# Constant products on TensorE in its waits, and the graph's last products reordered

**Trace summary.** The page is one execution under the profiler, slowest core; times in us unless marked ns, Lnnn a source line. Parts: engine busy times, 40 slices in busy tenths (PEclk is TensorE's granted clock), DMA queues, the critical chain, the costliest instruction groups (busy, mean ns, idle before and its releaser), DMA issues.

```text
span 1297.7 us, 58644 instructions
## 1 busy us (share of the span) xinstructions
PE 1090.0 (84%) x26129; PEld 769.1 (59%) x26129; DVE 945.9 (73%) x2016; ACT 673.9 (52%) x1289; POOL 458.2 (35%) x496
## 2 busy tenths in 40 slices
PE   3999978788777767888899588888899999789796
PEld 1444434566565656777778344468667774388453
DVE  4679791588787768887988575477778775767794
ACT  0353102355444545667677202455587775657781
POOL 0175632487368625863434086300011110000110
PEclk9999998799889989999999988889999999899897
DMA  9030220101010101010000465348700005878480
GB/s 381 7 130 1 87 77 2 43 15 42 1 49 16 41 4 49 16 59 17 0 0 1 184 219 216 149 165 333 282 2 1 2 2 218 320 269 335 188 309 19
DMA packets 22758, 137.88 MB, mean 106 GB/s; under 512 B 4784, under 2 KB 9776, under 8 KB 15488
## 3 DMA queue, kind: packets, MB, share of 16 engines
q1 hardware_dynamic: 17328, 127.58, 26.5%
q0 software_dynamic: 5328, 8.95, 2.1%
HBM read 130.72 MB, written 5.80 MB: 105 GB/s over the span
## 4 chain that ended last, share of the span: by engine, by line
PE 47%; DVE 20%; issue 11%; POOL 9%; ACT 6%; DMA 6%; DVEq 0%; POOLq 0%; ACTq 0%
PE ps_s L784 6%; DMA ring<-in_wstream 5%; POOL sorted_d L484 4%; DVE ring L1875 3%; PE ps_pt L794 3%; PE ps_s L1139 3%; PE ps_pt L806 3%; POOL arena L519 3%; PE ps_vh L1183 2%; PE ps_o L1183 2%; DVE arena L1697 2%; PE ps_pt L1169 2%; PE ps_vh L649 2%; DVE rsum L1801 2%; PE ps_o L649 2%
## 5 line engine op out<-in xcount | busy, mean ns | idle before, releaser
L1326 ACT ACTIVATE arena<-ps_s 128x512 f32<-128x512 f32 x264 | 152.9, 594 | 54.2 <-PE ps_s L784 52.9
L784 PE MATMUL ps_s<-wph,arena 64*30 64x64 f16 (+1 forms) x11264 | 163.3, 208 | 14.7 <-issue 13.7
L784 PEld LDWEIGHTS ps_s<-wph,arena 64*30 64x30 f16 x11264 | 137.4, 94 | 45.2 <-issue 41.8
L1875 DVE SCALAR_TENSOR_TENSOR ring<-ring,keysT 128x1024 f16<-128x1024 f32 x108 | 128.2, 1246 | 43.9 <-ACT keysT L1393 43.7
L484 POOL DMA_INDIRECT sorted_d<-arena,rowidx x128 | 127.8, 999 | 33.6 <-issue 31.9
L519 POOL TENSOR_TENSOR arena<-ring 128x480 f16<-128x480 f32 (+1 forms) x88 | 91.2, 1058 | 89.9 <-DVE arena L1807 89.7
L1393 ACT ACTIVATE keysT<-ring 128x1024 f16<-128x1024 f32 x108 | 105.1, 1048 | 31.6 <-DMA ring<-in_wstream 31.6
L519 POOL TENSOR_TENSOR arena<-arena 128x480 f16<-128x480 f32 (+1 forms) x88 | 89.7, 1041 | 82.4 <-DVE arena L1807 77.7
L794 PE MATMUL ps_pt<-ident,arena 128*128 128x128 f32 x352 | 61.0, 300 | 42.8 <-DVE arena L1807 22.7
L1346 ACT COPY arena<-ps_pt 128x256 f32<-128x256 f32 (+1 forms) x88 | 42.1, 479 | 91.8 <-PE ps_pt L806 91.7
L1801 DVE TENSOR_REDUCE rsum<-arena 128x16 f32<-128x480 f32 x88 | 57.0, 648 | 39.1 <-ACT arena L1333 39.0
(11 more groups left out here) (415 smaller groups left out, 2634.7 us busy)
## 6 DMA issues: line engine op xcount, KB each, us to landing
ring<-in_wstream SPq DMA_DIRECT2D x50, 2048.0 KB, 8.5
ring<-in_wstream SPq DMA_DIRECT2D x4, 1024.0 KB, 7.6
arena<-keys_d POOLq DMA_DIRECT2D x2, 2048.0 KB, 9.4
arena<-feat_d SPq DMA_DIRECT2D x10, 256.0 KB, 3.7
ring<-feat_d SPq DMA_DIRECT2D x10, 256.0 KB, 5.2
vals<-in_wstream SPq DMA_DIRECT2D x1, 2048.0 KB, 19.2
arena<-in_wstream SPq DMA_DIRECT2D x1, 2048.0 KB, 24.8
sorted_d<-arena,rowidx POOLq DMA_INDIRECT x128, 2.2
```

Source lines behind the costliest of these rows:

```text
L784: mm = nc.tensor.matmul(bank[32 * qd:32 * qd + TROWS, jj * O:(jj + 1) * O], xt[q, par, k, TROWS * a:TROWS * (a + 1)], wph[layer][q, k, hl, :],
L1326: nc.scalar.activation(y_sb[:, u % 2, 512 * i:512 * i + 512], y_bank[i % 2], ACT.Copy, scale=1.0 / WSCALE)\
L1875: V.scalar_tensor_tensor(low[:, q], raw[:, q], WSCALE, high[:, q], ALU.mult, ALU.subtract)\
```

**Old kernel.**

| what | value |
|---|---|
| time, median of 3 runs | 1303.39 us (1299.07 to 1303.96) |
| the profiled execution: its own time, its span | 1299.52 us, 1297.7 us |
| mean granted TensorE clock of that execution | 0.945 of full speed |
| TensorE (PE) busy | 1090.0 us (84%) |
| VectorE (DVE) busy | 945.9 us (73%) |
| ScalarE (ACT) busy | 673.9 us (52%) |
| TensorE's waits for the normalised tokens (6 waits) | 26.7 us, the longest 9.8 us |
| TensorE's wait for the routing | 3.0 us |

**Computes.**

```python
# graph stage (the part that the change touches is its end)
f3 = jnp.concatenate([feats, feats1, feats2], axis=1)      # 64 + 64 + 128 channels, 1024 points, 2 batches
h3 = jnp.einsum('oc,bcn->bon', W_conv3, f3)
x  = x + _lrelu(_instance_norm(h3, (2,)))
# five residual stages, each behind a layer norm; x is (2, 64, 1024)
x = x + _L0_attn_ref(_layernorm(x), ...)
x = x + _L0_ffn_ref(_layernorm(x), ...)
x = x + _L1_xattn_ref(_layernorm(x), ctx_4096, ...)
x = x + _L1_attn_ref(_layernorm(x), ...)
x = x + _L1_ffn_ref(_layernorm(x), ...)
# the last one: router product, softmax, top 8 of 64, w_dense @ expert_bias
```

**Modification.**

`fill` issues float16 products of a constant (the identity's bits, 128x128 by 128x256) into a PSUM bank whose content is not read. It is called ahead of each of the five waits for normalised tokens (72, 20, 25, 51 and 20 products) and of the wait for the routing (19). At the graph's close the `g01` products of both batches are issued ahead of the wait for `f2`, and the semaphore `h3_ps` counts each half of the columns (4 instead of 2), so that VectorE's statistics of the first half wait for that half alone.

```diff
+FILLS = (72, 20, 25, 51, 20, 19)
...
-            sp.wait_ge(S["h3_ps"], B)
+            sp.wait_ge(S["h3_ps"], 2 * B)
...
+            ident16 = ident[:].bitcast(F16)
+            def fill(bank, n):
+                for _ in range(n):
+                    nc.tensor.matmul(bank[:, 0:2 * P], ident16[:, 0:P], ident16, start=True, stop=True)
...
+            pe.wait_ge(S["hrow_ev"], ALL)
+            pe.wait_ge(S["pt_ev"], ALL)
+            for b in range(B):
+                pe.wait_ge(g01_in[b], 32)
+                for h in range(2):
+                    nc.tensor.matmul(ps_pt[64 * b:64 * b + 64, h, :], wconv3[:, 0, :], g01[b][:, 512 * h:512 * h + 512],
+                                     start=True, stop=False, skip_group_check=True)
             for b in range(B):
                 pe.wait_ge(S["feat_ready"], B + b + 1)
-                pe.wait_ge(S["hrow_ev"], ALL)
-                pe.wait_ge(g01_in[b], 32)
-                pe.wait_ge(S["pt_ev"], ALL)
                 for h in range(2):
-                    cols = slice(512 * h, 512 * h + 512)
-                    nc.tensor.matmul(ps_pt[64 * b:64 * b + 64, h, :], wconv3[:, 0, :], g01[b][:, cols], start=True, stop=False)
-                    mm = nc.tensor.matmul(ps_pt[64 * b:64 * b + 64, h, :], wconv3[:, 1, :], f2[b][:, cols], start=False, stop=True)
-                mm.then_inc(S["h3_ps"], 1)
+                    nc.tensor.matmul(ps_pt[64 * b:64 * b + 64, h, :], wconv3[:, 1, :], f2[b][:, 512 * h:512 * h + 512],
+                                     start=False, stop=True, skip_group_check=True).then_inc(S["h3_ps"], 1)
...
             def transpose_tokens(n):
+                fill(ps_s[:, 0, 0], FILLS[n])
...
             small_product("route", wroute, 64)
+            fill(ps_s[:, 0, 0], FILLS[5])
             pe.wait_ge(S["route_ready"], 1)
...
-            dve.wait_ge(S["h3_ps"], B)
             for h in range(2):
+                dve.wait_ge(S["h3_ps"], B + 1 + h)
                 link(V.bn_stats(bstat[:, h, :], ps_pt[:, h]))
```

**Effect.** Run time went down by 1.1%.

The kernel took 1286.96 us (median of 4 runs, 1286.26 to 1287.22) against 1301.23 us before (4 runs, 1297.45 to 1303.96): ratio 0.9891, 95% interval 0.9861 to 0.9922. A second measurement gave 1287.47 us against 1300.44 us, ratio 0.9903 (0.9881 to 0.9924). So it became 13 to 14 us faster, inside the predicted range, near its lower end.

A forecast was written before the change was run, and what follows sets the result against it. It took one chain (product, VectorE layer norm, transposes, next product) as the bound where the change acts, with TensorE at half clock behind norms; 2.4 + 0.6 + 2.6 + 3.0 + 3.0 = 11.6 us gave 1292 us, range 1286 to 1298.

The forecast's parts named there:

- The close: At the graph's close, fewer products before the last batch's statistics and overlapped halves: about 2.4 us earlier, all on the path.
- The first norm: Behind the norm after the graph's close, higher clock brings little, since VectorE's splitting and rotation bound that stage.
- The second norm: Behind it TensorE gains 2 us, but VectorE reaches the next norm only 0.64 us before it must wait: 0.6 us.
- The third norm: Behind it TensorE is the path to the first query product; full clock returns about 2.6 us, transposes included.
- The fourth norm: Behind it the same as at the third norm, at half clock for longer: about 3.0 us.
- The tail: Pure chain at the end: output product pairs at 1.02 us instead of 1.91, with the router product about 3.0 us.
- The fills: Constant products in the six gaps, 2.0 to 7.7 us long, fit in every gap and add nothing.

**Why the prediction was right in the sum and wrong in its terms.**

The main cause is shown: most of the gain comes from TensorE's clock, which the constant products keep at 2.4 GHz where it fell to 1.2 GHz behind a wait (granted clock 1.00 instead of 0.50 of full speed behind the first norm, 752 to 756 us, and 1.00 instead of 0.52 at the fourth). With the reordered close alone the kernel took 1299.0 us against 1300.5 us; with the constant products added to it, 1287.0 and 1287.5 us: some 12 us. Of the 14.3 us that its stages became shorter, 2.4 us are the close's. The constant products without the reordered close gave less, 1295.7 us; why the two parts together bring more than their sum is shown only in part (the first norm, below).

- **The close, said 2.4 us: right.** From the second map to the end of the residual add it takes 7.74 us instead of 10.12, and 7.75 us in the run that had this part alone.
- **The first norm, said to bring little because VectorE's splitting and rotation bound that stage: wrong, and the largest miss; it brought 4.4 us.** The larger part of it is a fall of the clock that the prediction did not count. Before the change, the clock fell a second time among the attention's short products, and from the eviction (ScalarE's copy out of PSUM) of the last value product to the second norm it took 28.1 us in both traces; after, it did not, and took 25.6 us. Without the 72 products the stage took 85.8 and 86.1 us, without the reordered close 85.3 and 86.2 us, with both 81.9 and 82.4 us: both parts are needed for the second fall to vanish. Why is open: TensorE's idle pieces just ahead of the place are the same (1.72 and 0.17 us, before and after). The other 1.9 us lie ahead of that eviction. There VectorE was not busy throughout: before the change it had waited 2.57 us (1.94 us in the second trace) for the second projection's eviction, where it begins the rotation; after, it waited 0.38 us. The first projection was evicted 12.3 us behind the graph's add after the change and 14.5 and 13.8 us before. With the 72 products alone taken out it was evicted 1.4 to 1.7 us later than with them, and the last value product about 1.2 us later (57.7 and 57.9 us behind the add instead of 56.3 and 56.8; 57.1 us with the reordered close alone). So a good part of this delay passed through VectorE: a busy engine was taken for the bound without looking for a wait in its row.
- **The second norm, said 0.6 us: 1.5 us.** VectorE's wait of 0.64 us is gone, as said. But the chain ahead of it, taken as fixed, moved too: the eight transposes took 1.12 us instead of 1.97, the gates' product 2.12 us instead of 3.99, and VectorE began its last split ahead of the next norm 16.7 us behind this norm's first read instead of 17.5.
- **The third norm, said 2.6 us: -0.3 us.** The clock was expected to stay up, and fell: VectorE was late there with splitting a weight, the wait lasted 4.85 us, 25 products filled 2.89 us of it, and 1.96 us stayed idle. With 40 products 0.31 us stayed idle, the clock stayed full, and the first query product was evicted 11.98 us behind the norm's first read instead of 14.80. So the step that failed was that these products hold the clock; the wait itself had grown, from 3.75 us. The size was right at the first product (2.8 us), but how much of it reaches the next norm is open: the stage took 266.7 us with the clock held and 265.5 to 269.2 us without.
- **The fourth norm, said 3.0 us: 4.1 us.** The first product was evicted 12.0 us behind the norm's first read instead of 15.5 and 14.1 us: 2.8 us, near the 3.0 said. The rest lies in the products and the last attention, where falls of the clock come and go, and is in part luck: with the same 51 products this stage took from 143.7 to 149.0 us in seven traces, 146.1 us in the mean, and without them 147.4 to 148.9 us in three.
- **The tail, said 3.0 us: 2.3 us.** The router's product took 1.97 us instead of 3.17. The last pair of output products took 1.50 us (1.91 us in the second trace), not the 1.02 us of full clock, since the clock fell before they ended.
- **The fills cost nothing: right.** They lasted 8.03, 2.35, 2.89, 5.73, 2.35 and 2.24 us, and TensorE was still idle for 0.6 to 2.0 us behind each.

The terms missed by +4.4, +0.9, -2.9, +1.1 and -0.7 us: 11.6 us said, 14.3 us in the stages and 13 to 14 us in the time. That the sum came within the range is in part luck, as the third norm's miss took back most of what the first brought unforeseen.

On the clock, the Trainium skill ("TensorE: Matmul & The Clock Gate", Part 1) says that the window in which the hardware watches TensorE's activity runs freely, and that the same kernel therefore shows a different number of slow products from run to run. The traces agree as far as they go: the same 51 products were followed by no fall, by two or by three among the weight products. The second fall in the attention shows no such scatter: it was absent in three traces of three, and there in seven of seven.

**What to carry to other kernels.**

Where a norm or a routing step leaves TensorE idle and the next stage starts from its product, constant products that fill nearly all of the wait, and end before its data come, saved here what the slow clock cost at the first product behind it (2.8 us at the fourth norm); measure how much idle is left in the changed kernel, since the wait may have grown (here from 3.75 to 4.85 us at the third norm). Before calling an engine the bound of a stage, look for one wait in its row that ends with the product in question. With such changes, total times scatter with the falls elsewhere; compare stages over several traces.

**What the runs showed of the hardware that was not expected.**

The clock fell though TensorE's idle pieces were short: behind 1.96 us of idle at the third norm, and once, with the constant products alone, in the first projections after pieces of 1.88 and 0.64 us. Yet in the other trace of that kernel it stayed full behind the same pieces, and with the whole change behind 1.22 and 0.64 us in the same place. The parts of the change did not add up in the total times (by the medians 1.4 us for the reordered close and 4.8 us for the constant products, 13 to 14 us together); in the stages, 7.2 and 8.5 us for the constant products alone and 6.9 us for the one trace of the close alone, of which only the close's 2.4 us can be assigned to it. By these sums 3 to 5 us of the 14.3 us come only with both parts; the vanished second fall (2.5 us) is the one piece of them that the traces show. What shifts the falls was not isolated.
